# Three difference tiles per row of one query half, and for both halves in the first round: a change to the row maxima of an attention kernel

**Profile.** One profiled execution on the slowest core, in us unless ns is written; L12 is line 12 of the kernel. 1 busy time (PEld: TensorE's weight loads), 2 busy tenths in 40 slices (PEclk: granted clock), 3 DMA queues, 4 the chain that ended last, 5 costly groups with the idle time before them and its releaser, 6 DMA issues. The chain is left out here.

```text
span 4102.7 us, 73780 instructions
## 1 busy us (share of the span) xinstructions
PE 3869.0 (94%) x25940; PEld 1542.0 (38%) x25940; DVE 3014.4 (73%) x5717; ACT 2742.5 (67%) x5203; POOL 258.3 (6%) x361
## 2 busy tenths in 40 slices
PE   8985998888899999999999999999999999998878
PEld 5653665555322222222222222222222222224546
DVE  3249443247898899989899899998989998953426
ACT  1234212113539999999999999999999999995202
POOL 0001000011710000000000000000000000000001
PEclk9998998889869999999999999999999999999979
DMA  3000003621510110101101101101101011002361
GB/s 99 0 0 0 0 0 123 254 116 46 159 25 5 30 30 9 30 15 24 30 5 31 32 5 30 33 5 30 30 9 29 16 23 30 5 9 85 137 275 41
DMA packets 89495, 190.59 MB, mean 46 GB/s; under 512 B 21641, under 2 KB 49513, under 8 KB 86297
## 3 DMA queue, kind: packets, MB, share of 16 engines
q1 hardware_dynamic: 89240, 186.98, 14.9%
HBM read 164.49 MB, written 17.56 MB: 44 GB/s over the span
## 5 line engine op out<-in xcount | busy, mean ns | idle before, releaser
L1637 ACT ACTIVATE pb<-ps 128x512 f32<-128x512 f32 x4096 | 2127.9, 609 | 130.5 <-PE ps L1816 115.1
L1878 DVE TENSOR_REDUCE mp<-ps 128x1 f32<-128x512 f32 x2976 | 1906.9, 686 | 216.7 <-PE ps L1749 195.6
L1816 PE MATMUL ps<-q_high,k_high 64*128 64x512 bf16 x4096 | 1287.7, 379 | 0.0
L1811 PE MATMUL ps<-q_rest,k_rest 35*128 35x512 bf16 x4096 | 1226.0, 380 | 0.0
L1749 PE MATMUL ps<-k_high,q_high 64*128 64x512 bf16 x3472 | 1206.6, 380 | 0.4 <-ACT raised L1624 0.2
L1769 PE MATMUL ps<-pb,vst 128*32 128x512 f32 x8200 | 1092.1, 605 | 0.8 <-ACT pb L1637 0.8
L1811 PEld LDWEIGHTS ps<-q_rest,k_rest 35*128 35x128 bf16 x4096 | 305.4, 93 | 994.7 <-ACT pb L1637 841.8
L1749 PEld LDWEIGHTS ps<-k_high,q_high 64*128 64x128 bf16 x3472 | 324.8, 94 | 461.2 <-DVE mp L1878 292.6
L1816 PEld LDWEIGHTS ps<-q_high,k_high 64*128 64x128 bf16 x4096 | 382.8, 95 | 106.4 <-issue 0.3
L1624 ACT ACTIVATE raised<-ps 128x512 f32<-128x512 f32 x496 | 295.3, 595 | 141.1 <-PE ps L1749 141.1
L1876 DVE CUSTOM_DVE_ANT_0 raised<-ps,raised 128x512 f32<-128x512 f32 x496 | 340.5, 686 | 26.5 <-ACT raised L1624 6.7
(11 more groups left out here) (336 smaller groups left out, 2817.0 us busy)
## 6 DMA issues: line engine op xcount, KB each, us to landing
ring<-in_e_W SPq DMA_DIRECT2D x12, 2048.0 KB, 21.3
ring_again<-in_e_W SPq DMA_DIRECT2D x12, 2048.0 KB, 21.4
k_high<-qk_parts SPq DMA_DIRECT2D x60, 256.0 KB, 4.0
ring<-in_e_Wg SPq DMA_DIRECT2D x6, 2048.0 KB, 24.0
qk_parts<-part SPq DMA_DIRECT2D x32, 384.0 KB, 2.6
ring_again<-in_e_Wg SPq DMA_DIRECT2D x6, 2048.0 KB, 23.8
k_rest<-qk_parts SPq DMA_DIRECT2D x64, 128.0 KB, 4.4
invb<-inverse_sums SPq DMA_DIRECT2D x32, 256.0 KB
```

Source lines behind the costliest of these rows:

```text
L1637: nc.scalar.activation(pb[:, (4 * kt + j) % PRING, :], ps[:, SC + j, :], ACT.Exp).then_inc(sem("exp_done"), 1)
L1811: nc.tensor.matmul(ps[:, SC + j, :], k_rest[r:r + LOW_ROWS, b, keys], q_rest[r:r + LOW_ROWS, b, queries], start=True, stop=False)
L1816: nc.tensor.matmul(ps[:, SC + j, :], k_high[r:r + ROW_TILE, b, keys], q_high[r:r + ROW_TILE, b, queries], start=False, stop=True).then_inc ...
L1878: nc.vector.tensor_reduce(most, scored, AX.X, ALU.max).then_inc(sem("slot_used"), 1)
```

**Old kernel.**

| what | before |
|---|---|
| median of 3 executions | 4109.44 us (4109.12 to 4109.79) |
| the profiled execution's own time, its span | 4104.64 us, 4102.7 us |
| TensorE busy | 3869.0 us (94%), 25940 matmuls |
| VectorE busy | 3014.4 us (73%) |
| ScalarE busy | 2742.5 us (67%) |
| GpSimd busy | 258.3 us (6%) |
| mean granted TensorE clock | 0.955 of full speed |
| row-maximum reductions on VectorE in the rounds (L1878) | 2976, 1906.9 us |
| sums with the positive part on VectorE (L1876) | 496, 340.5 us |
| positive parts on ScalarE (L1624) | 496, 295.3 us |
| exponentials on ScalarE (L1637) | 4096, 2127.9 us |

**Task.**

```python
def _L1_attn_ref(x, w_qkv, w_out, b_out):
    ...
    q = _apply_rope(q, cos, sin)
    k = _apply_rope(k, cos, sin)
    scores = jnp.einsum('bhsd,bhtd->bhst', q, k) * SCALE
    attn = jax.nn.softmax(scores, axis=-1)
    out = jnp.einsum('bhst,bhtd->bhsd', attn, v)
    ...
```

**Patch.** Three of the four key chunk pairs (2 and 3, 4 and 5, 6 and 7) are now made by a difference tile for the query half x = 1, and none for x = 0; before, one pair was made so for both halves. A round then has 24 difference tiles where it had 16, and 80 plain reductions where it had 96. In the first round the three pairs are made so for both halves, 48 difference tiles in all, over eight banks in place of three, with `pb` as the place of the positive parts. `project` forms and stores three chunk differences and not one; the loads of them change with it. The bias that GpSimd adds to `X` moves behind the first `split_maxima`, and the transpose of the shift rows moves from key tile 29 to key tile 28 of a round, behind `weigh_values`.

```diff
 AHEAD = 20
-MAX_AT = MAXES - AHEAD + 11
+MAX_AT = MAXES - AHEAD + 7
 INVERSE_AT = 27
...
 EARLY = T - CH
 PRING = 8
 STEP = NCH
-KEYS_OF = ((0, 1, 2, 3, STEP, 6, 4, 5), (STEP, 6, 0, 1, 2, 3, 4, 5))
+PAIRED = (2, 4, 6)
+STEPS = len(PAIRED)
+KEYS_OF = (tuple(range(NCH)), (STEP, 2, STEP + 1, 4, STEP + 2, 6, 0, 1))
+FIRST_KEYS = ((0,), (1,), (STEP, 2), (STEP + 1, 4), (STEP + 2, 6))
...
-            k_step = sb("k_step", [P, 2, CH], bf16, stack=s7)
-            steps_of_keys = nc.dram_tensor("key_steps", (2, D, CH), bf16, kind="Internal").ap()
+            k_step = sb("k_step", [P, 2, STEPS * CH], bf16, stack=s7)
+            steps_of_keys = nc.dram_tensor("key_steps", (2, D, STEPS * CH), bf16, kind="Internal").ap()
...
+            def load_steps(sp, h, b, x, columns, done):
+                step = steps_of_keys[:, ds(h * HD, HD), columns].rearrange("s d c -> d s c")
                 for at in (x * ROW_TILE, x * ROW_TILE + 32):
-                    sp.dma_start(k_step[at:at + 32, b, :], step).then_inc(sem(done), 16)
-
...
@@ -1328,12 +1332,23 @@
                             sp.dma_start(parts[m // 2, :, (m % 2) * P:(m % 2 + 1) * P, ds(n * CH, CH)].rearrange("s p c -> p s c"),
                                          part[:, m, :, :]).then_inc(sem(f"part_stored{m}"), 16)
 
+                    def step_stores(pair):
+                        for k in range(KD):
+                            sp.wait_ge(sem("step_split"), KD * pair + k + 1)
+                            sp.dma_start(steps_of_keys[:, k * P:(k + 1) * P, ds(pair * CH, CH)].rearrange("s p c -> p s c"),
+                                         step_part[:, k, :, :]).then_inc(sem("step_stored"), 16)
+
...
+                    stores(1)
+                    chunk(3, 1)
+                    with sp.Fori(1, NCH // 2 - 1) as i:
                         stores(2 * i)
                         chunk(2 * i + 2, 0)
                         stores(2 * i + 1)
+                        step_stores(i - 1)
                         chunk(2 * i + 3, 1)
                     stores(NCH - 2)
                     for m in range(ITEMS):
...
+                    sp.wait_ge(sem("step_stored"), 16 * KD * (STEPS - 1))
+                    for x in range(2):
+                        load_steps(sp, 0, 0, x, slice(0, (STEPS - 1) * CH), "early_loaded")
...
-                        sp.dma_start(steps_of_keys[:, k * P:(k + 1) * P, :].rearrange("s p c -> p s c"),
-                                     step_part[:, k, :, :]).then_inc(sem("step_stored"), 16)
+                    step_stores(STEPS - 1)
...
                                 nc.scalar.activation(part[:, m - 1, 1, :], tb[:, m - 1, :], ACT.Copy).then_inc(sem("middle_done"), 1)
+                        if pair is not None and par == 1 and pair is not LAST:
+                            for k in range(KD):
+                                act.wait_ge(sem("keys_differ"), KD * pair + k + 1)
+                                if not isinstance(pair, int) or pair > 0:
+                                    act.wait_ge(sem("step_stored"), 16 * KD * pair)
+                                nc.scalar.activation(step_part[:, k, 0, :], kdiff[:, k, :], ACT.Copy).then_inc(sem("step_first"), 1)
...
-                    with act.Fori(0, NCH // 2 - 1) as i:
-                        chunk(2 * i, 0)
-                        chunk(2 * i + 1, 1)
-                    chunk(NCH - 2, 0)
-                    chunk(NCH - 1, 1)
+                    chunk(0, 0, None)
+                    chunk(1, 1, None)
...
+                    chunk(NCH - 2, 0, LAST)
+                    chunk(NCH - 1, 1, LAST)
...
+                    def split_steps(pair):
+                        for k in range(KD):
+                            pool.wait_ge(sem("step_first"), KD * pair + k + 1)
+                            nc.gpsimd.tensor_tensor(step_part[:, k, 1, :], kdiff[:, k, :], step_part[:, k, 0, :], ALU.subtract).then_inc(sem("step_split"), 1)
...
+                    def differ(n, pair):
+                        for k in range(KD):
+                            dve.wait_ge(sem("rotated"), (n + 1) * ITEMS + KD + k + 1)
+                            dve.wait_ge(sem("keys_kept"), KD * pair + k + 1)
+                            nc.vector.tensor_tensor(kdiff[:, k, :], ta[:, KD + k, :], kdiff[:, k, :], ALU.subtract).then_inc(sem("keys_differ"), 1)
+
...
+                    chunk(1, 1)
+                    with dve.Fori(1, NCH // 2 - 1) as i:
                         chunk(2 * i, 0)
                         chunk(2 * i + 1, 1)
-
-                    diff = Steps(dve, sem("diff_step"))
-                    dve.wait_ge(sem("rotated"), ITEMS * (NCH + 1))
-                    dve.wait_ge(sem("keys_kept"), KD)
+                        differ(2 * i + 1, i - 1)
+                    chunk(NCH - 2, 0)
+                    chunk(NCH - 1, 1)
+                    differ(NCH - 1, LAST)
...
                     for k in range(KD):
-                        diff.add(nc.vector.tensor_tensor(kdiff[:, k, :], ta[:, KD + k, :], kdiff[:, k, :], ALU.subtract))
-                    diff.wait()
-                    for k in range(KD):
-                        diff.add(nc.vector.tensor_copy(step_part[:, k, 0, :], kdiff[:, k, :]))
-                    diff.wait()
+                        nc.vector.tensor_copy(step_part[:, k, 0, :], kdiff[:, k, :]).then_inc(sem("step_first"), 1)
+                    dve.wait_ge(sem("step_first"), KD * STEPS)
                     for k in range(KD):
                         nc.vector.tensor_tensor(step_part[:, k, 1, :], kdiff[:, k, :], step_part[:, k, 0, :],
                                                 ALU.subtract).then_inc(sem("step_split"), 1)
...
+        QM, QS, QR, QO = 12 * 16, 8 * 16, 2 * 16, 4 * 16
+        QE, QL = 14 * 16, 11 * 16
+        FIRST_RING = 8
         with ExitStack() as s9:
             q_rest = sb("q_rest", [P, 2, HALF], bf16, stack=s9)
...
+                return sum(tile_of(m % MAXES)[2] in keys for m in range(first, last))
+
+            ALL_STEPS = tuple(STEP + i for i in range(STEPS))
+            UPPER = {STEP + i: "step_raised" for i in range(STEPS)} | {c: "pair_used" for c in PAIRED}
+            STEPS_FIRST = MAXES // NCH * STEPS
+            STEPS_AHEAD, STEPS_ROUND = count(ALL_STEPS, 0, AHEAD), count(ALL_STEPS, 0, MAXES)
...
             def first_order():
-                by_chunk = sorted(range(MAXES), key=lambda m: m // 2 % NCH)
-                return by_chunk
+
+                return [(keys, x, t) for group in FIRST_KEYS for t in range(BLOCK // P) for keys in group for x in (1, 0)]
...
                         for x in range(2):
                             load_high(sp, h, b, x, 0, slice(x * HALF, (x + 1) * HALF), "high_loaded")
                             load_high(sp, h, b, x, 1, everything, "high_loaded")
-                            load_step(sp, h, b, x, "high_loaded")
+                        load_steps(sp, h, b, 1, slice(0, STEPS * CH), "high_loaded")
...
@@ -1629,22 +1687,30 @@
                             for j in range(4):
                                 m = 4 * kt + j
                                 which, later = maximum_of(m)
-                                if tile_of(which)[2] == STEP and not last and (more or not later):
-                                    nth = STEPS_AHEAD + count(STEP, AHEAD, m + AHEAD + 1)
-                                    act.wait_ge(sem("pair_used"), STEPS_ROUND * it + nth - 2)
-                                    raise_step(SLOT0 + SLOTS * it + turn_of(m), MB + (SLOT0 + turn_of(m)) % MRING, nth - 1)
+                                if tile_of(which)[2] >= STEP and not last and (more or not later):
+                                    nth = STEPS_AHEAD + count(ALL_STEPS, AHEAD, m + AHEAD + 1)
+                                    act.wait_ge(sem("pair_used"), STEPS_ROUND * it + STEPS_FIRST + nth - 2)
+                                    raise_step(SLOT0 + SLOTS * it + turn_of(m), MB + (SLOT0 + turn_of(m)) % MRING, raised[:, nth % 2, :])
                                 act.wait_ge(sem("score_done"), 4 * KT * it + 4 * kt + j + 1)
                                 nc.scalar.activation(pb[:, (4 * kt + j) % PRING, :], ps[:, SC + j, :], ACT.Exp).then_inc(sem("exp_done"), 1)
                             if kt == 0:
                                 save(it)
 
+                    act.wait_ge(sem("step_stored"), 16 * KD * STEPS)
+                    nth = 0
+                    for slot, (keys, x, t) in enumerate(first_order()):
+                        if keys >= STEP:
+                            nth = nth + 1
+                            if nth > PRING // 2:
+                                act.wait_ge(sem("pair_used"), nth - PRING // 2)
+                            raise_step(slot, slot % FIRST_RING, pb[:, nth % (PRING // 2), :])
                     nth = 0
                     for m in range(AHEAD):
...
+                    pool.wait_ge(sem("step_stored"), 16 * KD * STEPS)
...
                     for g in range(4):
```

(190 more changed lines are left out.)

45 lines of the change are left out of this document (21 added, 24 removed).

**Estimate beforehand.** In the rounds TensorE, ScalarE and VectorE were taken to be tied by three banks, ahead of them VectorE alone to limit. 4109 - 7 (rounds) - 22 (first round) + 5 (projection) = 4085 us, range 4045 to 4125.

**Outcome.** About level: a run takes 0.21% more time than it did.

The kernel after takes 4116.39 us (median of 20 runs, 4110.69 to 4123.66) where the kernel before took 4109.1 us (20 runs) on the same chip: a ratio of 1.0021 with a 95% interval of 1.0015 to 1.0028. It is a little slower (0.2%), where 4085 us and a gain were forecast. The profiled execution took 4115.09 us, its span is 4113.3 us (before 4102.7).

A forecast was written before the change was run, and what follows sets the result against it.

The forecast's parts named there:

- The first round by sums of pairs: Ahead of the rounds, VectorE alone limits: 128 reductions in 76.6 us become 32 reductions and 48 sums, 52 us; 22 us less.
- the projection: Two more chunk differences, 2.4 us on VectorE each, plus copies and splits partly in idle time: about 5 us more.
- the 48 sums: VectorE's sums ahead of the rounds, at most 0.69 us each, 33 us in all.
- starting and ending: Allowance for starting and ending the work on first maxima ahead of the rounds: perhaps 2 us.
- Key tiles that ScalarE clears: In the rounds, four key tiles take 9.87 us, where they took 9.90; 7 us less over 31 rounds.
- The way in which it could be slower: In the rounds, ScalarE's waits reach TensorE: 10.3 us per four key tiles, 99 us more, about 4190 us; chance of slower 0.23.
- the sum over the rounds: Gain per four key tiles, 0.03 us, times 8 a round and 31 rounds: 7 us less.

**Why the prediction was wrong.**

The main cause: ScalarE runs the rounds as a loop, and after the change each jump back to its start waits for instructions to be fetched. In one round ScalarE idled for 1.31 us there, and TensorE 1.28 us behind it; such idle time, 1.29 to 2.19 us, stands at all 29 jumps back, and at none in the kernel before. The packets of the instruction queue q14 rose from 68 to 219. Moved along the program by some 110 instructions of no effect, the same loop lost that idle time, the packets fell to 74 (only ScalarE's program was touched, so they were ScalarE's), and the kernel took 4065.76 us, 1.1% less than the kernel before. Between this kernel and the change as it was, the 31 intervals between the reductions that each round makes of its maxima differ by 50.3 us (2453.2 and 2503.5), about 1.7 us for each of the loop's 29 jumps back. That loss is larger than all that the change gains.

What the change gains was forecast rightly in kind, and too small, point by point (a key tile is TensorE's work on 128 keys, 32 of them a round; a positive part is what ScalarE keeps of a difference tile):

- *The first round by sums of pairs, 22 us less, and the projection, 5 us more.* Measured: the stage of the first maxima took 48.7 us where it took 76.7, 28 us less, and began 5.3 us later, 22.7 us gained together against a forecast of 17. Of the 6 us that the stage gained beyond the forecast, 3.8 are the 48 sums: one follows another at 0.61 us (1131.62, 1132.23), not at its full length of 0.69 us. The other 2 us had been put for starting and ending, which the stage doesn't show.
- *Key tiles that ScalarE clears take 2.41 us, but two of three are held back to 2.48 by its five instructions.* Measured: 2.41, 2.44, 2.45 and 2.50 us, 9.80 for four where they took 9.90 and 9.87 was forecast. ScalarE's five instructions start every 0.49 us, so they hold the key tile back less. With the loop moved to where the jumps leave no gap, the 31 intervals took 2453.2 us, before 2473.3: 20 us gained where 7 were forecast.
- *The way in which it could be slower: ScalarE, without slack, hands its waits to TensorE and three key tiles in four take 2.60 us.* It did not happen: behind the start of the round those key tiles took 2.41 to 2.45 us, once 2.54. The second of a round did grow, from 2.50 to 2.93 us (2.94 without the gap), but the two around the transpose of the shift rows took 5.01 us where they had taken 5.45, so that these two cancel.

The step that failed is the sum over the rounds. It multiplied the length of four key tiles by eight and by 31 and took the start of a round to be as free as it had been. That was what the trace of the kernel before showed, eight exponentials running on across the jump. But the change touches that place: it adds 24 instructions to ScalarE's loop and, with the work of the projection and of the first round, 150 instructions ahead of it. No term of the sum stood for where a loop's code lies; the runs put that term at 50.3 us. Without the gap the kernel takes 4066 us, a gain as forecast, and a larger one. That the measured 4116.39 us still lies between 4045 and 4125 is luck: two gains that were put too low and a loss that was not in the sum nearly cancel.

That position, and not length or order alone, decides whether there is a gap is shown in both kernels. The loop of 364 instructions has the gap when it begins at instruction 617 or 664 of ScalarE's program and not at 727. The kernel before, with its 340, has no gap at 467, and has one at 530: with 64 instructions of no effect ahead of the loop it took 4137.8 us where it had taken 4110.16, about 1.0 us for each of 29 jumps. With the positive part moved off the first key tile of a round the gap was still there (1.21 us in one round, 218 packets), but the kernel took 4095.07 us. So an order with an exponential first seems to show less of the wait; as that order was not run without the gap, this stays open.

The Trainium skill ("Runtime: NRT & Kernel Launch", section "Instruction fetch mechanics") says that instructions are prefetched purely in sequence and: "A taken branch whose target isn't in the current 2-page window forces a DMA fetch of the target page before execution can continue". The trace agrees on the wait, 1.2 to 2.2 us idle on ScalarE here. The same section gives blocks of 16 KiB. For ScalarE the trace differs: the packets of q14 are of 8 KB (1.79 MB in 219), five more for each jump, which is no whole number of such blocks; those of q8 are of 16 KB (3.06 MB in 187).

How many blocks an engine keeps was not measured; the five positions only show that some 60 instructions up or down decide. Nor is it shown what fills the idle time: at each jump one packet of q14 starts 0.16 to 0.47 us ahead of it and another behind its end, none within it.

**What to carry to other kernels.**

Where an engine with no slack runs a loop, look at the first instruction of each pass and at the instruction queue's packets, before and after: idle time there in every pass, with a few more packets a pass, points to a fetch at the jump and not to the wait that the trace names. It depends on where the loop's code lies, so a change that only adds instructions ahead of a loop can cost more than it gains, and moving the loop by instructions of no effect tells it (and here cured it). A gain computed from the steady part of a loop has to be checked against the length of a whole pass.

**What the runs showed of the hardware that was not expected.**

A loop of 340 or 364 ScalarE instructions jumps back without any gap at some positions (467 and 727) and with 1.2 to 2.2 us at others (530, 617 and 664), and then brings about five packets of 8 KB a jump (145 more packets in 29 jumps). The same loop moved by 63 instructions made a kernel 28 us slower, and one moved by 110 made it 50 us faster, with the computation unchanged. The custom sum with maximum follows itself at 0.61 us, like the plain reduction at 0.60, although the profile puts an extra read of 0.08 us behind each sum.
